# The weights of four projections are put head by head once by VectorE, and the first loads and VectorE's early work are rearranged

### What is the reference?

```python
x = x + L0_attn(layernorm(x), Wqkv, Wproj, lambdas)     # tokens in 2 tiles of 128: causal, 32 query heads on 8 key heads, HD = 8
x = x + L0_xattn(layernorm(x), ctx, Wq, bq, Wk, ...)    # 16 heads, 512 keys
x = x + L0_ffn(layernorm(x), w1, b1, w2, b2)            # binarised weights, gelu
x = x + L1_attn(layernorm(x), Wq, Wk, Wv, Wo)           # hyperbolic, 16 heads
x = x + L1_xattn(layernorm(x), ctx, Wq, bq, ...)        # 16 heads, 512 keys, then relu MLP
x = x + L1_ffn(layernorm(x), w_gate, w_up, w_down)      # SwiGLU

def L0_attn(x, Wqkv, Wproj, ...):                      
    q, k, v = split(x @ Wqkv)
    aw = softmax(mask(q @ k.T / sqrt(8)))
    aw = aw[:, :, 0] - lam * aw[:, :, 1]                # two softmaxes per head
    ...
```

### What was edited?

Weights are copied into a head-by-head layout once by VectorE: those of a0 right after the first norm (two copies into `wn0`), those of a1 during c0 (one copy into `w_hn`), those of the two query projections by the instruction that centres them. The projections then read them contiguously, and where two adjoin they are one product. The a0 weights are loaded in two halves of the partitions, over ScalarE's and SyncE's queues. Of the products on ones, 11 stand ahead of the first norm and 2 between its transposes and the projection. ScalarE now takes the context keys of c0, and VectorE the context values; both masks and the pick are made before VectorE's splitting of a0. Semaphore counts follow the loads, which are grouped otherwise.

```diff
-WARM = dict(a0=12, a1=18, c1=6)
+WARM = dict(a0=11, a1=18, c1=6)
...
+        wn0, w_hn = sb("wn0", [P, (QH + KVH) * HD]), sb("w_hn", [P, 2, D])
...
+            def warm_a0(b, count):
+
+                for _ in range(count):
+                    nc.tensor.matmul(bank(b), ones_b[:, 0:P], ones_b, start=True, stop=True)
...
+                if r == 0 and k == "a0":
+                    warm_a0(1, 2)
...
             def project_a0(r=0):
 
+                if r == 0:
+                    pe.wait_ge(ini["natural"], 2)
                 for j in range(TILES):
-                    for first, n in ((0, QH * HD), (QH * HD, KVH * HD), (W_A0["v"], 64)):
-                        w = wa0[:, first:first + n]
-                        if first < W_A0["v"]:
-                            w = w.rearrange("p (d c) -> p c d", d=HD)
-                        last = nc.tensor.matmul(bank(j)[:, first:first + n], xT[:, j * P:(j + 1) * P], w, start=True, stop=True)
+                    for first, n in ((0, (QH + KVH) * HD), (W_A0["v"], 64)):
+                        w = wa0 if first == W_A0["v"] else wn0
+                        last = nc.tensor.matmul(bank(j)[:, first:first + n], xT[:, j * P:(j + 1) * P], w[:, first:first + n],
+                                                start=True, stop=True)
                     last.then_inc(split_a0["mm"], 1)
...
                 if b in (8, 9):
                     pe.wait_ge(J["v_ev"], r + 1)
+                    pe.wait_ge(split_ck["hv"], 1)
...
                 nc.tensor.matmul(bank(3 + 2 * i)[:, 0:D], ones[:, :], w[:, 0:D], start=True, stop=True)
-                nc.tensor.matmul(bank(3 + 2 * i)[:, D:2 * D], ones[:, :], bias_diag[:, i, :].rearrange("p (d h) -> p h d", d=HD),
-                                 start=True, stop=True).then_inc(centre["sum"], 1)
+                nc.tensor.matmul(bank(3 + 2 * i)[:, D:2 * D], ones[:, :], bias_diag[:, i, :], start=True, stop=True).then_inc(centre["sum"], 1)
 
             def project_query(k, r=0):
 
                 i = 0 if k == "c0" else 1
                 pe.wait_ge(centre["w"], 2 * (i + 1))
-                w = w_q[:, i, :].rearrange("p (d h) -> p h d", d=HD)
                 for j in range(TILES):
-                    last = nc.tensor.matmul(bank(0)[:, j * P:(j + 1) * P], xT[:, j * P:(j + 1) * P], w, start=True, stop=True)
+                    last = nc.tensor.matmul(bank(0)[:, j * P:(j + 1) * P], xT[:, j * P:(j + 1) * P], w_q[:, i, :],
+                                            start=True, stop=True)
                 last.then_inc(query[k]["mm"], 1)
...
-                        project_ctx_values(0, 5)
+                        pe.wait_ge(split_a0["v_ev"], 1)
+                        pe.wait_ge(split_a0["low"], 1)
+                        project_ctx_values(0, 0)
...
-                        if k == "a0" and i == 1:
-                            pe.wait_ge(split_ck["hv"], 1)
...
             def project_a1():
 
                 pe.wait_ge(ld["late"], 16 * 4)
+                pe.wait_ge(ini["natural"], 3)
                 for j in range(TILES):
-                    for i in range(3):
-                        w = w_h[:, i, :] if i == 2 else w_h[:, i, :].rearrange("p (d h) -> p h d", d=HD)
-                        last = nc.tensor.matmul(bank(4 + j)[:, i * D:(i + 1) * D], xT[:, j * P:(j + 1) * P], w, start=True, stop=True)
+                    for first, w in ((0, w_hn[:, :, :].rearrange("p i d -> p (i d)")), (2 * D, w_h[:, 2, :])):
+                        last = nc.tensor.matmul(bank(4 + j)[:, first:first + w.shape[1]], xT[:, j * P:(j + 1) * P], w,
+                                                start=True, stop=True)
                     last.then_inc(split_a1["mm"], 1)
...
-            for _ in range(WARM["a0"]):
-                nc.tensor.matmul(bank(0), ones_b[:, 0:P], ones_b, start=True, stop=True)
-            pe.wait_ge(ld["a0"], 16 * 2)
+            warm_a0(0, WARM["a0"])
+            pe.wait_ge(ld["a0"], 16 * 3)
             norm_pe("a0")
...
-            def ctx_keys_act():
-                high_part(split_ck, 2, rest["ck"][:, 1, :], bank(2), cols[:, COL["c1k"]:COL["c1k"] + 1])
-
-            def ctx_values_act(i):
-                act.wait_ge(split_ck["v_mm"], i + 1)
-                nc.scalar.activation(v_ck, bank(3 if i else 5), ACT.Copy).then_inc(split_ck["hv"], 1)
+            def ctx_keys_act(i, k):
+                act.wait_ge(ld["second"], 16 * 3)
+                high_part(split_ck, i + 1, rest["ck"][:, i, :], bank(2 if i else 4), cols[:, COL[k + "k"]:COL[k + "k"] + 1])
+
+            def ctx_values_act():
+                act.wait_ge(split_ck["v_mm"], 2)
+                nc.scalar.activation(v_ck, bank(3), ACT.Copy).then_inc(split_ck["hv"], 1)
...
-            act.dma_start(wa0[:, 0:W_A0["ident"]], in_a0[:, 0:W_A0["ident"]]).then_inc(ld["a0"], 16)
+            act.dma_start(wa0[P // 2:, 0:W_A0["ident"]], in_a0[P // 2:, 0:W_A0["ident"]]).then_inc(ld["a0"], 16)
             act.wait_ge(ini["eps"], 3)
             nc.scalar.activation(eps_col[:, 3:4], eps_col[:, 0:1], ACT.Sqrt)
             norm_act("a0")
             xT_act("a0")
             split_a0_act()
-            ctx_values_act(0)
+            ctx_keys_act(0, "c0")
             batches_act()
...
             def split_a0_dve(r=0):
+                if r == 0:
+                    masks_dve()
                 for j in range(TILES if r else 1):
                     rest_a0(j, r)
                     for what in "kq":
                         middle_a0(j, r, what)
                         low_a0(j, r, what)
-                if r == 0:
-                    masks_dve()
                 for b in BY_DVE:
...
+            def by_head(x):
+
+                return x.rearrange("p (h d) -> p d h", d=HD)
+
+            def by_d(x):
+                return x.rearrange("p (d h) -> p d h", d=HD)
+
             def centre_dve(i, w):
 
                 o = bank(3 + 2 * i)
                 dve.wait_ge(centre["sum"], i + 1)
-                nc.vector.scalar_tensor_tensor(w_q[:, i, :], o[:, 0:D], -1.0 / D, w[:, 0:D], ALU.mult, ALU.add).then_inc(centre["w"], 1)
-                nc.vector.tensor_copy(bias_q[:, i, :], o[:, D:2 * D]).then_inc(centre["w"], 1)
-
-            def ctx_keys_dve():
-
-                dve.wait_ge(split_ck["mm"], 1)
-                dve.wait_ge(ld["second"], 16 * 3)
-                nc.vector.tensor_scalar(rest["ck"][:, 0, :], bank(4), cols[:, COL["c0k"]:COL["c0k"] + 1], None, ALU.add)\
-                    .then_inc(split_ck["h"], 1)
+                nc.vector.scalar_tensor_tensor(by_head(w_q[:, i, :]), by_d(o[:, 0:D]), -1.0 / D, by_d(w[:, 0:D]), ALU.mult, ALU.add)\
+                    .then_inc(centre["w"], 1)
+                nc.vector.tensor_copy(by_head(bias_q[:, i, :]), by_d(o[:, D:2 * D])).then_inc(centre["w"], 1)
+
+            def natural_a0():
+
+                dve.wait_ge(ld["a0"], 16 * A0_LOADS)
+                for first, n in ((0, QH * HD), (QH * HD, KVH * HD)):
+                    nc.vector.tensor_copy(by_head(wn0[:, first:first + n]), by_d(wa0[:, first:first + n])).then_inc(ini["natural"], 1)
+
+            def natural_a1():
+
+                dve.wait_ge(ld["late"], 16 * 4)
+                nc.vector.tensor_copy(w_hn[:, :, :].rearrange("p i (h d) -> p i d h", d=HD),
+                                      w_h[:, 0:2, :].rearrange("p i (d h) -> p i d h", d=HD)).then_inc(ini["natural"], 1)
+
+            def ctx_values_dve():
+
+                dve.wait_ge(split_ck["v_mm"], 1)
+                nc.vector.tensor_copy(v_ck, bank(0)).then_inc(split_ck["hv"], 1)
...
                         if k == "c0" and i == 1:
+                            natural_a1()
                             verdict_dve()
...
             norm_dve("a0")
+            natural_a0()
             nc.vector.memset(qs[64:P, :].bitcast(F32)[:, ZEROS:], 0.0).then_inc(ini["zeros"], 1)
-            split_a0_dve()
-            ctx_keys_dve()
             nc.vector.memset(m_last[:, :].bitcast(F32), 0.0).then_inc(ini["pick"], 1)
             dve.wait_ge(ini["pick"], 1)
 
+            dve.wait_ge(ld["a0"], 16 * 3)
             nc.vector.tensor_reduce(pick[:, :], ident[:, 0:STACK].rearrange("p (s c) -> p c s", c=16), AX.X, ALU.max)\
                 .then_inc(ini["pick"], 1)
+            split_a0_dve()
+            ctx_values_dve()
...
             sp.dma_start(x_res[0:P // 2, :, :], x_all[0].rearrange("(p j) d -> p j d", j=TILES)[0:P // 2]).then_inc(ld["x"], 16)
             sp.dma_start(ident, in_a0[:, W_A0["ident"]:W_A0["proj"]]).then_inc(ld["a0"], 16)
+            sp.dma_start(wa0[0:P // 2, 0:W_A0["ident"]], in_a0[0:P // 2, 0:W_A0["ident"]]).then_inc(ld["a0"], 16)
             for dst, src in ((cols[:, :], in_cols), (ctxT[:, :], ctx_all[0]), (w_ctx[:, 0:2 * D], in_ctx[:, 0:2 * D])):
                 sp.dma_start(dst, src).then_inc(ld["second"], 16)
-            for dst, src in ((consts[:, :], in_const), (lam_in[:, :, :].rearrange("p a n -> p (a n)"), in_lam),
```

(40 more changed lines are left out.)

### What does the profiler show before the change?

One profiled execution on the slowest core, in us unless ns is written; L12 is line 12 of the kernel. 1 busy time (PEld: TensorE's weight loads), 2 busy tenths in 40 slices (PEclk: granted clock), 3 DMA queues, 4 the chain that ended last, 5 costly groups with the idle time before them and its releaser, 6 DMA issues.

```text
span 198.3 us, 4051 instructions; the slowest of 8 cores (197.0 to 198.3 us)
## 1 busy us (share of the span) xinstructions
PE 170.7 (86%) x1509; PEld 100.7 (51%) x1526; DVE 118.8 (60%) x322; ACT 125.7 (63%) x215; POOL 81.2 (41%) x194
## 2 busy tenths in 40 slices
PE   7999889879796989999889995879389989998983
PEld 2466566668565555444358553424145645443552
DVE  5698887762254798873273467414646987830341
ACT  3276788457545668778257797976447398794450
POOL 8068888139890163238910006739200332210000
PEclk9999999999999999999999999999958999999999
DMA  5852000029985200000000000039000000000001
GB/s 89 200 157 15 3 5 4 6 85 245 207 193 157 107 0 3 0 0 5 2 2 3 0 0 0 3 112 128 0 0 3 3 0 0 3 3 3 0 0 33
DMA packets 7715, 8.82 MB, mean 44 GB/s; under 512 B 3465, under 2 KB 5705, under 8 KB 7689
## 3 DMA queue, kind: packets, MB, share of 16 engines
q1 hardware_dynamic: 6473, 5.88, 12.3%
q0 software_dynamic: 992, 2.36, 5.8%
q10 hardware_dynamic: 224, 0.26, 0.7%
HBM read 7.48 MB, written 0.98 MB: 43 GB/s over the span
## 4 chain that ended last, share of the span: by engine, by line
PE 59%; DVE 26%; ACT 10%; issue 4%; DVEq 0%
PE ps L680 11%; DVE mx L1457 9%; PE ps L634 5%; PE ps L607 5%; ACT probs L1167 5%; PE ps L482 4%; PE ps L795 3%; PE ps L1015 3%; PE ps L847 2%; PE ps L622 2%; PE ps L648 2%; PE ps L719 2%; PE ps L853 2%; PE ps L863 1%; PE ps L873 1%
## 5 line engine op out<-in xcount | busy, mean ns | idle before, releaser
L1167 ACT ACTIVATE probs<-ps 128x1024 f32<-128x1024 f32 (+1 forms) x48 | 45.5, 955 | 14.3 <-PE ps L658 8.4
L1457 DVE TENSOR_REDUCE mx<-ps 128x1 f32<-128x512 f32 x64 | 40.3, 685 | 8.7 <-PE ps L607 6.7
L482 PE MATMUL ps<-mask_qk,identb 128*128 128x512 bf16 x92 | 24.9, 401 | 0.6 <-issue 0.5
L607 PE MATMUL ps<-ks_c,qc 128*128 128x512 bf16 x56 | 19.9, 386 | 2.4 <-DVE mx L1457 2.0
L399 POOL CAST nat<-mx 128x4 bf16<-128x4 f32 x16 | 3.2, 201 | 45.5 <-DVE mx L1457 45.5
L680 PE MATMUL ps<-probs,v_c 128*32 128x256 f32 x256 | 19.6, 390 | 1.1 <-ACT probs L1167 1.1
L1473 DVE RECIPROCAL rden<-ps 128x8 f32<-128x8 f32 x20 | 4.1, 205 | 26.1 <-PE ps L795 26.1
L634 PE MATMUL ps<-qc,ks_c 128*128 128x256 bf16 x128 | 19.3, 273 | 0.0
L482 PEld LDWEIGHTS ps<-mask_qk,identb 128*128 128x128 bf16 x97 | 9.8, 103 | 9.1 <-issue 2.3
L634 PEld LDWEIGHTS ps<-qc,ks_c 128*128 128x128 bf16 x128 | 11.3, 98 | 5.1 <-issue 1.6
L680 PE MATMUL ps<-probs,v_a 128*32 128x256 f32 (+1 forms) x192 | 11.1, 350 | 2.1 <-ACT probs L1167 2.0
(11 more groups left out here) (309 smaller groups left out, 380.4 us busy)
## 6 DMA issues: line engine op xcount, KB each, us to landing
chk<-ctx_all SPq DMA_DIRECT2D x1, 1344.0 KB, 16.5
ks_c<-parts_k_c POOLq DMA_DIRECT2D x8, 128.0 KB, 5.0
chk<-x_all SPq DMA_DIRECT2D x1, 1024.0 KB, 8.8
parts_k_c<-parts_ck POOLq DMA_DIRECT2D x2, 384.0 KB, 3.7
f2w<-w_f SPq DMA_DIRECT2D x1, 576.0 KB, 5.0
f1w<-w_f SPq DMA_DIRECT2D x1, 512.0 KB, 6.4
ks_c<-parts_k_c POOLq DMA_DIRECT2D x8, 64.0 KB, 6.7
rows<-bias_rows SPq DMA_DIRECT2D x1, 320.0 KB, 4.7
```

Source lines behind the costliest of these rows:

```text
L482: nc.tensor.matmul(bank(b), identb[:, :], mask_qk[:, :, :].rearrange("p a b -> p (a b)"), start=True, stop=True)
L607: return nc.tensor.matmul(o, pair_of(h)[base:base + n, qt * P:(qt + 1) * P], k_stack[k][base:base + n, h * SC:(h + 1) * SC], start=True, s ...
L1167: nc.scalar.activation(o[:, :, 0:n], slot[:, :, 0:n], ACT.Exp, scale=SCALE, bias=eps_col[:, 2:3] if c.kind == "hyper" else 0.0).then_inc(A ...
L1457: return nc.vector.tensor_reduce(mx[:, f:f + 1], src, AX.X, ALU.max, negate=True)
```

### How fast was the old version?

| | |
|---|---|
| median of 3 runs | 200.13 us (199.85 to 200.17) |
| profiled execution, its own time | 200.1 us |
| its span, slowest core | 198.3 us (cores: 197.0 to 198.3 us) |
| PE busy | 170.7 us (86%) |
| DVE busy | 118.8 us (60%) |
| ACT busy | 125.7 us (63%) |
| chain that ended last, by engine | PE 59%, DVE 26%, ACT 10%, issue 4% |

### Faster or slower?

Run time went up by 0.68%.

| | before | after |
|---|---|---|
| median of six runs | 200.15 us | 201.57 us (200.19 to 202.33) |
| ratio | 1 | 1.0068 (95% interval 1.0036 to 1.0099) |
| profiled execution, its own time | 200.1 us | 200.19 us |
| its span, slowest core | 198.3 us | 198.4 us |
| PE, DVE, ACT busy | 170.7, 118.8, 125.7 us | 171.4, 120.1, 125.5 us |

The kernel got slower by 0.7%. The profiled execution is the fastest of the six. In the other five the slowest core took 199.4 to 200.4 us, at a granted clock of 0.957 to 0.965. One thing is needed to read the medians further down: the kernel before itself fell into two groups on the chip of the first four experiments, 21 executions of 199.8 to 200.6 us and 10 of 201.5 to 202.5 us. A median jumps between two such groups, so a ratio, which comes with its interval from the executions compared, is not the quotient of the two medians.

What follows compares the result with a forecast made beforehand. The prediction took TensorE to lead the chain at each changed projection. From 200.1 us it took 1.78 us off, added 0.3 us for the extra copy and counted the start as zero: 198.6 us, range 197.6 to 199.8 us.

Steps and rivals of the forecast that it cites:

- Strided weights: At the changed projections, a 128-column product at strided weights was said to cost 0.17 us more than at contiguous ones.
- the estimate of 1.58 us: Hyperbolic projection: two 256-wide products at 0.45 us and two at 0.34 us, 1.58 us instead of 2.46, so 0.88 off.
- All four places: Centring 0.22 us, two cross-attention query projections 0.34 us each, hyperbolic projection 0.88 us: all on the chain, 1.78 us off.
- The extra copy in the first cross attention: VectorE's reordering of the hyperbolic weights inside the first cross attention was expected to give 0.3 us back.
- The start comes to zero: At the start, 0.5 us or more gained on the first tile's projection is lost to VectorE's list; zero within 0.4 us.
- The strongest way to the other side: At the start, weights about 1 us late and VectorE's list another 1 us: 200.6 us; chance of slower 0.08.

Runs made afterwards that it cites:

- the first four experiments: Changed kernel again 202.14 us; with seven products filling TensorE's early idle stretch 200.27 us; with masks moved back 202.16 us; kernel before with later projections alone 201.93 us.

### Why was the prediction wrong?

The prediction said 198.6 us, faster; the kernel took 201.57 us, slower than 200.15 us before. The main cause is TensorE's clock at the start. The change frees TensorE from the projections of the first attention about 1.1 us sooner (the next product starts 2.03 us after ScalarE begins to copy the turned activations, before 3.13 us), and makes VectorE deliver the split keys later. Between the two TensorE idles 1.3 to 1.9 us, where it had no hole. Four of eight cores then fell to 1.2 GHz from about 12 to 15.7 us. From the start of that copy to the first row maximum those took 10.02 to 10.21 us. The others took 8.14 to 8.61 us, and the kernel before 8.21 us. With seven otherwise useless products put into that hole, the kernel took 200.27 us instead of 202.14 us on the same chip, and no core lost the clock there.

The Trainium skill, "TensorE: Matmul & The Clock Gate", section "What's actually happening", says that a monitor of TensorE's recent activity chooses between 1.2 and 2.4 GHz, and that it runs free of the kernel's start, so that the point of change varies. The traces fit: only those two levels are seen, and of cores that idled the same 1.80 us some fell and some did not.

The slowest core sets the time, and one short spell at the start does not yet make the kernel slower than before: in the traced execution, the fastest of the six, the cores that fell took 198.0 to 198.4 us in all, against 198.3 us for the slowest core before. What costs is a longer spell or a second one. In the traces of the changed kernel and its variants the cores with one early spell of 3.4 us took 197.7 to 198.8 us (one more, where a load had come late, 200.1 us), and those with one of 6.8 us, or with another in the hyperbolic stage besides, 199.6 to 200.8 us. The other five executions of the changed kernel fit this: their slowest cores have a mean granted clock of 0.957 to 0.965, the traced ones that fell 0.983.

Step by step:

- **Strided weights cost 0.17 us per product of 128 columns more than contiguous ones: real at full clock, but mis-sized and taken from a wrong pair.** The 1.02 us for two strided products was the part on the chain of a projection that took 1.22 us at half clock; the 0.68 us beside it was at full clock. At full clock the query projection of the first cross attention went from 1.12 to 0.71 us, 0.20 us for each of its two products, and the hyperbolic projection from 2.45 to 1.57 us. That the latter met the estimate of 1.58 us was in part luck, since the surcharge in it was too small. The Trainium skill, "SBUF — State Buffer", section "Door 1: The DMA port swizzle", says that four float32 fit a 16-byte line and that each access to a new line costs extra. These views step by 8 to 32 elements, and the trace agrees with a surcharge at full clock; at half clock it shows none, 1.22 us either way.
- **All four places lie on the chain, 1.78 us in all: this step failed.** About 0.73 us came through. The first query projection gave 0.41 us. The second gave nothing, 1.22 us both before and after, because TensorE is at half clock there in both kernels (0.5 at 144 to 148 us before). The centring gave nothing: beside it a second path ended only 0.1 us earlier, the output projection's second product, which waits for a copy of ScalarE, and from the output projection to the residual add it is 1.90 us in both. The hyperbolic projection gave 0.32 of 0.88 us, since the first tile's scaling waits for a scale that ScalarE delivers after a table load of 1.28 us.
- **The extra copy in the first cross attention costs 0.3 us: wrong.** It took 0.39 us in a stretch where VectorE waited for TensorE anyway (1.33 us before the change), and from the first row maximum to the residual add the stage kept its 34.48 us.
- **The start comes to zero, within 0.4 us: this step failed, and it turned the sign.** For the cores that kept their clock it was nearly right, 8.14 to 8.61 us against 8.21 us. The prediction had VectorE's list start the remainder of the split later, which it did (at 9.83 to 10.16 us, before at 8.60 to 9.53 us), and TensorE done sooner. It set these two against each other as times, and did not look at the idle stretch that they open between them. Filling that stretch was worth 1.9 us.
- **The strongest way to the other side was named as a load 1 us late plus a longer VectorE list, 200.6 us: wrong.** The weights were not late: TensorE's first transposes began at 5.64 to 5.94 us on the traced cores, before at 5.64 to 6.37 us. The list alone did not make the kernel slow, since the filled kernel has the same list.

The same thing seems to happen a second time, smaller. In the hyperbolic stage 18 products follow the projection to keep TensorE busy. The projection ends 0.88 us sooner and its result is ready only 0.32 us sooner, so the hole behind the 18 products grew from 1.22 to 1.75 us on every core. One core of eight fell to half clock at 120 to 127 us and took 30.6 us for what follows, the other seven 29.5 to 29.8 us. With 21 products there and the start filled too, the kernel took 199.88 us, 0.44% less than before (0.01 to 0.87%). That is what the whole change is worth with the holes filled, and not the 0.73 us of the projections alone: part goes back at the start, where most filled cores took 8.5 to 8.6 us to the first row maximum against 8.21 us before.

Open remain why an idle stretch of the same length costs the clock on one core and not on the next, beyond its varying position, and part of what the kernel with only the later projections changed lost. It took 201.93 us where 199.4 us was expected. Two of its cores had half clock for 6.8 us in the old start, and 0.36 us more went by before the add of the first cross attention on every core, for no reason that the trace shows.

### What carries over to other kernels?

- When a change makes TensorE finish sooner ahead of a wait, price the idle stretch too. Write down TensorE's holes before and after on every core and compare the granted clock, not just on the slowest core: the mean of a core (0.983) was the same for cores with the early spell and for two without it, whose spell near 145 us lasted 6.8 instead of 3.4 us.
- Products that keep the clock are counted for one schedule. After any change to what stands around them, count them again. Here 7 and 3 more products turned +0.7% into -0.4%, each against the kernel before on its own chip.
- A faster instruction on the chain gives only the distance to the next thing that its reader waits for. Look up what else the reader waits for, and at which clock the instruction runs. Do not price a step from two rows at different clocks.

### What was not expected of the hardware?

- At half clock the strided and the contiguous query projection take the same 1.22 us. At full clock they take 1.12 and 0.71 us. So the strided one hardly gains from the doubled clock, and the contiguous one much.
- With an idle stretch of 1.0 to 2.2 us at the start, half clock for 3.4 or 6.8 us followed on 13 of 32 traced cores (the changed kernel twice, the masks moved, and 21 products in the hyperbolic stage alone). The 13 had idled 1.33 to 1.93 us. With the stretch filled by seven products it followed on one of 16, and that was one of two where a late load had opened it again.
- VectorE's centring copies became slower with strided operands, 0.39 us each instead of 0.29 and 0.28 us, without any effect on the time.
